# A LayerNorm, scan and ternary feed-forward layer on eight cores: weight visits reordered, down weights through two buffers, another load order into the last stage

**Profile.** How to read it: one execution, slowest core, us unless ns; L and a number is a source line. 1 busy time by engine, 2 the same in 40 slices (tenths; PEclk the granted TensorE clock), 3 DMA queues, 4 the chain that set the end, 5 groups by cost and what they waited for, 6 DMA issues and landing times.

```text
span 1879.2 us, 30188 instructions; the slowest of 8 cores (1845.2 to 1879.2 us)
## 1 busy us (share of the span) xinstructions
PE 1586.2 (84%) x8870; PEld 874.3 (47%) x8870; DVE 1260.6 (67%) x1798; ACT 887.8 (47%) x1232; POOL 498.1 (27%) x588
## 2 busy tenths in 40 slices
PE   5898759769588888989988988898982499999998
PEld 2343324334233333434433433343331388888887
DVE  5664568689876777777878787789754045554553
ACT  4675457446456666666756665656651200000000
POOL 0121122222112322322444454445432111101100
PEclk9998889889788999999999999999997799999999
DMA  9997566254535576666566676678679599998972
GB/s 305 296 287 213 151 196 225 89 178 155 188 63 123 102 145 133 144 142 127 105 121 149 137 150 112 131 139 155 122 144 230 108 168 169 174 197 169 180 163 80
DMA packets 316640, 298.90 MB, mean 159 GB/s; under 512 B 225088, under 2 KB 258112, under 8 KB 315968
## 3 DMA queue, kind: packets, MB, share of 16 engines
q1 hardware_dynamic: 295808, 244.39, 54.3%
q0 software_dynamic: 20096, 52.44, 14.8%
q10 hardware_dynamic: 576, 0.15, 0.0%
HBM read 177.35 MB, written 91.24 MB: 143 GB/s over the span
## 4 chain that ended last, share of the span: by engine, by line
PE 41%; DMA 20%; DVE 16%; issue 10%; POOL 5%; ACT 4%; SPq 4%; DVEq 1%; ACTq 0%; POOLq 0%
PE pb L1441 20%; PE pb L1395 14%; DMA scr_wd<-comb 9%; PE pb L1478 6%; DMA wds<-wdown 3%; SPq L467 2%; DMA xnT<-tr 2%; DVE hx L999 2%; POOL qtr L631 2%; DVE comb L847 1%; DMA slot<-wup 1%; DMA bc<-scr_dp 1%; DVE wds L840 1%; ACT H L1217 1%; DMA wast<-wattn 1%
## 5 line engine op out<-in xcount | busy, mean ns | idle before, releaser
L1395 PE MATMUL pb<-Wg,xc 128*128 128x512 fp8e4 x1792 | 482.7, 394 | 123.9 <-DVE H L872 57.9
L1395 PE MATMUL pb<-Wu,xc 128*128 128x512 fp8e4 x1792 | 476.9, 390 | 0.0
L1478 PE MATMUL pb<-xnT,Wa 128*128 128x512 bf16 x1536 | 355.9, 393 | 18.5 <-ACT sg L1271 13.4
L1395 PEld LDWEIGHTS pb<-Wg,xc 128*128 128x128 f16 x1792 | 174.6, 100 | 365.8 <-issue 183.5
L1395 PEld LDWEIGHTS pb<-Wu,xc 128*128 128x128 f16 x1792 | 179.9, 100 | 226.0 <-issue 25.7
L1441 PE MATMUL pb<-B,Wd 128*128 128x256 f16 x2048 | 233.4, 275 | 44.3 <-DVE o L945 22.5
L1217 ACT ACTIVATE H<-H,dxg 128x512 f32<-128x512 f32 x192 | 138.2, 720 | 271.3 <-DVE H L861 153.7
L631 POOL TENSOR_SCALAR qtr<-H 128x1024 f16<-128x1024 f32 x128 | 135.5, 1059 | 453.4 <-ACT H L1224 414.9
L1478 PEld LDWEIGHTS pb<-xnT,Wa 128*128 128x128 bf16 x1536 | 153.6, 101 | 206.6 <-issue 44.6
L1441 PEld LDWEIGHTS pb<-B,Wd 128*128 128x128 fp8e4 x2048 | 202.1, 99 | 70.7 <-issue 45.3
L1237 ACT ACTIVATE o<-pb 128x512 f32<-128x512 f32 x48 | 28.6, 597 | 360.2 <-PE pb L1441 351.2
(11 more groups left out here) (101 smaller groups left out, 1885.4 us busy)
## 6 DMA issues: line engine op xcount, KB each, us to landing
xin<-x SPq DMA_DIRECT2D x64, 512.0 KB, 7.1
wds<-wdown SPq DMA_DIRECT2D x64, 512.0 KB, 4.8
scr_q<-qtr SPq DMA_DIRECT2D x128, 256.0 KB, 4.3
slot<-wup SPq DMA_DIRECT2D x28, 1024.0 KB, 6.8
slot<-wgate SPq DMA_DIRECT2D x24, 1024.0 KB, 13.8
scr_hT<-hx POOLq DMA_DIRECT2D x64, 256.0 KB, 5.3
scr_hT<-xT POOLq DMA_DIRECT2D x64, 256.0 KB, 6.4
hy<-scr_hT POOLq DMA_DIRECT2D x64, 256.0 KB, 4.9
```

Of the source, the lines that this page charges most:

```text
L1395: mm = e.matmul(pb[bank][:], xc[i % 2][:, X_SIDE[p], c * 128:(c + 1) * 128], w[:, W_SIDE[p], c * 512:(c + 1) * 512], start=(c == 0 and p i ...
L1478: mm = e.matmul(bank[:], Wa[:, t * 1024 + c * 128:t * 1024 + (c + 1) * 128], xnT[b % 2][:, c, :], start=(c == 0), stop=(c == 7))
```

**Old kernel.**

| | before |
|---|---|
| time, median of 3 (lowest, highest), us | 1887.14 (1879.83, 1965.9) |
| profiled execution: time / its span, us | 1880.73 / 1879.2 |
| busy of the span: TensorE, VectorE, ScalarE, GpSimd | 84%, 67%, 47%, 27% |
| 600 to 900 us (rounds): TensorE busy in each 100 us | 92.16, 88.95, 88.01 |
| 1,200 to 1,300 us (rounds): TensorE, VectorE busy, us of 100 | 90.15, 82.64 |
| 1,400 to 1,500 us: TensorE busy of 100 us, granted clock | 43.47, 0.74 |
| 1,600 to 1,700 us (last stage): the same | 100.00, 1.00 |
| hidden maximum (L899), mean of one, ns | 2280 |

**Reference program.**

```python
xn = layernorm(x)
scan = linear_scan(sigmoid(xn @ Wg + bg) * tanh(xn @ Wv + bv), 0.001 + 0.998 * sigmoid(xn @ Wd + bd))
def weight_quant(w):                       # ternary, one scale for a matrix
    scale = 1 / clip(mean(abs(w)), 1e-5)
    return clip(round(w * scale), -1, 1) / scale
def act_quant(x):                          # 8 bits, one scale for a row
    scale = 127 / clip(max(abs(x), axis=-1), 1e-5)
    return clip(round(x * scale), -128, 127) / scale
bitlinear = lambda x, w: act_quant(x) @ weight_quant(w).T
h = silu(bitlinear(xn, w_gate)) * bitlinear(xn, w_up)      # 4,096 inner channels
out = x + scan + bitlinear(h, w_down)
```

**Patch.**

- The order of the visits to the gate and up units and the slots they use are new, and of the four sums over a pair of weight units, two follow the second unit's clip and the other two stand before the next clip.
- The down weights pass through two buffers: for the mean in 45 pieces of up to 736 columns, then in 64 pieces of 512 columns, two in a round. The scratch tensor's layout keeps the seven combinations of a block of columns together.
- On VectorE C11 stands ahead of the maximum of the round before; on ScalarE one activation (`silu` 11) moves ahead of two copies.
- The first token block's B is transposed in rounds 61 and 62 and the first two Wd are loaded in round 63; the second block's transposes stand between the stores of the last rows. Addresses change to suit. The first output step's order on ScalarE, VectorE and GpSimd changes too.

```diff
-        for g, k, u, j in ((0, 6, 8, 6), (1, 7, 9, 7), (2, 8, 10, 8), (3, 9, 11, 9), (4, 10, 4, 6), (5, 11, 5, 8),
-                           (6, 4, 6, 7), (7, 5, 7, 9)):
-            put(GATE, 1, g, k, load=False)
-            put(UP, 0, u, j)
-        for g, k, u, j in ((8, 10, 0, 7), (9, 11, 1, 9), (10, 6, 2, 10), (11, 8, 3, 11)):
+        for u, k in ((0, 6), (1, 7), (2, 8)):
+            put(GATE, 1, u, k, load=False)
+        for u, k, g, j in ((8, 6, 3, 9), (9, 7, 4, 10), (10, 8, 5, 11), (11, 9, 6, 4), (4, 10, 7, 5)):
+            put(UP, 0, u, k)
+            put(GATE, 1, g, j, load=False)
+        for u, k in ((5, 11), (6, 6), (7, 8)):
+            put(UP, 0, u, k)
+        for g, k, u, j in ((8, 9, 0, 7), (9, 10, 1, 11), (10, 6, 2, 9), (11, 8, 3, 10)):
             put(GATE, 1, g, k)
             put(UP, 0, u, j, keep=True)
-        for u, k in ((0, 7), (1, 9), (2, 10), (3, 11)):
+        for u, k in ((0, 7), (1, 11), (2, 9), (3, 10)):
             put(UP, 1, u, k, load=False)
-        for u, k in ((4, 9), (5, 10), (6, 11), (7, 9), (8, 10), (9, 11), (10, 10), (11, 11)):
+        for u, k in ((4, 11), (5, 9), (6, 10), (7, 11), (8, 10), (9, 11), (10, 10), (11, 11)):
             put(UP, 1, u, k)
...
+SUMS = [(736 * k, min(736, 32768 - 736 * k)) for k in range(45)]
...
-        wds = at("wds", [128, 1024], F32, 178176)
-        comb = at("comb", [128, 7, 256], FP8, 182272)
-
...
+        wsum = [at(f"wsum{j}", [128, 736], F32, 178176 + 2944 * j) for j in range(2)]
+        wds = [at(f"wds{j}", [128, 512], F32, 178176 + 2048 * j) for j in range(2)]
+        comb = [at(f"comb{j}", [128, 7, 128], FP8, 182272 + 896 * j) for j in range(2)]
+
+        Wd = [at(f"Wd{m}", [128, 16, 7, 128], FP8, o) for m, o in enumerate((24576, 67584, 86016, 100352))]
+        B11 = [at(f"B11_{j}", [128, 16, 256], F16, o) for j, o in enumerate((0, 114688))]
+        B12 = [at(f"B12_{j}", [128, 16, 256], F16, o) for j, o in enumerate((43008, 122880))]
+        B22 = [at(f"B22_{j}", [128, 16, 256], F16, o) for j, o in enumerate((8192, 131072))]
+        B21 = [at(f"B21_{j}", [128, 16, 256], F16, o) for j, o in enumerate((51200, 139264))]
+        T1 = [at(f"T1_{j}", [128, 16, 256], F16, o) for j, o in enumerate((16384, 147456))]
+        T2 = [at(f"T2_{j}", [128, 16, 256], F16, o) for j, o in enumerate((59392, 155648))]
...
+            def load_sum(k):
+                col, width = SUMS[k]
+                if k < 2:
                     e.wait_ge(dve_clip, 32)
+                else:
+                    e.wait_ge(act_dabs if k % 2 else dve_dabs, k // 2)
+                e.dma_start(out=wsum[k % 2][:, 0:width], in_=d_wd[:, col:col + width]).then_inc(wds_in[k % 2], 16)
+
+            def load_down(u):
+                if u < 2:
+                    e.wait_ge(dve_dabs, 23)
+                    e.wait_ge(act_dabs, 22)
+                else:
+                    e.wait_ge(dve_dclip, u - 1)
+                e.dma_start(out=wds[u % 2][:], in_=d_wd[:, u * 512:(u + 1) * 512]).then_inc(wds_in[u % 2], 16)
+
+            def store_down(u):
+                m, c = divmod(u, 16)
+                e.wait_ge(pool_dt, 4 * (u + 1))
+                e.dma_start(out=d_wq[m][:, c, :, :], in_=comb[u % 2][:]).then_inc(wd_out[u % 2], 16)
 
             def load_wd(m, rounds):
                 e.wait_ge(pe_p[3], 2 * rounds)
-                e.wait_ge(wd_out, 16 * 8 * (m + 1))
+                for j in range(2):
+                    e.wait_ge(wd_out[j], 16 * 8 * (m + 1))
                 e.dma_start(out=Wd[m][:], in_=d_wq[m]).then_inc(wd_in[m], 16)
...
-                if r == 3:
-                    load_down(0)
-                for k, (at_round, on_act) in enumerate(sums):
-                    if at_round == r and not on_act:
-                        load_down(k + 1)
+                if 4 <= r <= 25:
+                    load_sum(2 * r - 6)
                 if 30 <= r < 61:
-                    load_down(r + 3)
+                    load_down(2 * r - 58)
+                    load_down(2 * r - 57)
                 if r >= 5:
                     store_q(r - 5, 1)
+                if r == 61 or r == 62:
+                    e.wait_ge(pe_p[3], 2 * r)
+                if r == 61:
+                    turn_b(0, 0, 0, B11, b11_in)
+                    turn_b(0, 0, 1, B12, b12_in)
+                if r == 62:
+                    turn_b(0, 1, 1, B22, b22_in)
+                    turn_b(0, 1, 0, B21, b21_in)
+                if r == 63:
+                    load_wd(0, 63)
+                    load_wd(1, 63)
                 if 30 <= r <= 61:
-                    store_down(r - 30)
-                if r == 61:
-                    load_wd(0, 61)
-                    turn_b(0, 0, 0, B11, b11_in)
-                if r == 62:
-                    load_wd(1, 62)
-                    turn_b(0, 0, 1, B12, b12_in)
-                    turn_b(0, 1, 1, B22, b22_in)
-                if r == 63:
-                    e.wait_ge(pe_p[3], 2 * 63)
-                    turn_b(0, 1, 0, B21, b21_in)
+                    store_down(2 * r - 60)
+                    store_down(2 * r - 59)
...
+                if r == 3:
+                    load_sum(0)
+                    load_sum(1)
+                if 4 <= r <= 24:
+                    load_sum(2 * r - 5)
+                if r == 28:
+                    load_down(0)
+                    load_down(1)
 
             store_q(59, 0)
             store_q(59, 1)
...
                 store_q(r, 0)
                 store_q(r, 1)
+                if r == 60:
+                    e.wait_ge(hid[11], ROUNDS)
+                    e.wait_ge(hid[12], ROUNDS)
+                    e.wait_ge(hid[22], ROUNDS)
+                    turn_b(1, 0, 0, B11, b11_in)
+                elif r == 61:
+                    turn_b(1, 0, 1, B12, b12_in)
+                elif r == 62:
+                    turn_b(1, 1, 1, B22, b22_in)
+                else:
+                    turn_b(1, 1, 0, B21, b21_in)
             for dd in range(16):
                 b, j = divmod(dd, 2)
-                ahead = j == 0 and b + 1 < NB
+                ahead = j == 0 and 0 < b < NB - 1
                 if ahead:
...
+                    e.wait_ge(pe_p[4], ALL + 2 * b)
                     turn_b(b + 1, 0, 0, B11, b11_in)
                     turn_b(b + 1, 0, 1, B12, b12_in)
                 if dd:
                     store_y(4 * dd - 2)
                     store_y(4 * dd - 1)
                 if ahead:
-                    if b:
-                        e.wait_ge(pe_p[3], ALL + 2 * b)
+                    e.wait_ge(pe_p[3], ALL + 2 * b)
                     turn_b(b + 1, 1, 1, B22, b22_in)
...
-                if 30 <= r <= 61:
-                    down_weight_sums(r - 30)
                 if r >= 5:
                     hidden_row(r - 5, 1)
+                if 30 <= r <= 61:
+                    down_weight_sums(2 * r - 60)
+                    down_weight_sums(2 * r - 59)
...
+            for r in range(60, 62):
+                hidden_row(r, 0)
+                hidden_row(r, 1)
...
-                    weight_sums(v)
-
-            def weight_sums(v):
+                    weight_sums(v, 0)
+                if v + 1 == len(plan.units):
+                    weight_sums(v, 1)
+
+            def weight_sums(v, second):
...
+                if not second:
+                    e.wait_ge(dve_clip, plan.clip_no[v])
+                    e.tensor_tensor(t1, b12, b11, OP.subtract, saturate=False).then_inc(dve_wt, 1)
+                    e.wait_ge(dve_wt, k + 1)
+                    e.tensor_tensor(b12, b22, b12, OP.subtract, saturate=False).then_inc(dve_wt, 1)
+                else:
+                    e.wait_ge(dve_wt, k + 2)
+                    e.tensor_tensor(t2, b12, b11, OP.add, saturate=False).then_inc(dve_wt, 1)
+                    e.wait_ge(dve_wt, k + 3)
+                    e.tensor_tensor(t4, b21, t2, OP.subtract, saturate=False).then_inc(dve_wt, 1)
...
-            def down_round(k):
-                e.wait_ge(wds_in, 16 * (33 + k))
+            def down_round(u):
+                e.wait_ge(wds_in[u % 2], 16 * ((22 if u % 2 else 23) + u // 2 + 1))
                 e.wait_ge(dve_mscale, 15)
+                e.tensor_scalar(wds[u % 2][:], wds[u % 2][:], wsc[:, 16:17], MAGIC, OP.mult, OP.add).then_inc(dve_dround, 1)
+
+            def down_clip(u):
+                e.wait_ge(dve_dround, u + 1)
+                if u >= 2:
+                    e.wait_ge(wd_out[u % 2], 16 * (u // 2))
+                low = wds[u % 2][:].bitcast(I16).rearrange("p (q n two) -> p q n two", q=4, two=2)[:, :, :, 0]
+                e.tensor_scalar(comb[u % 2][:, 0:4, :], low, 1.0, -1.0, OP.min, OP.max,
+                                saturate=False).then_inc(dve_dclip, 1)
...
+                if 4 <= r <= 26:
+                    down_sum(2 * r - 8)
                 if 30 <= r <= 61:
-                    down_round(r - 30)
-                    down_clip(r - 30)
+                    down_round(2 * r - 60)
```

(107 more changed lines are left out.)

56 lines of the change are left out of this document (11 added, 45 removed).

**Outcome.** New time over old: 0.947, so faster.

The changed kernel took 1785.67 us (median of 4 runs, 1771.51 to 1797.0), the kernel before 1888.12 us (median of 4): a ratio of 0.947, with a 95% interval from 0.938 to 0.956. That is about 100 us less.

A forecast was written before the change was run, and what follows sets the result against it. The prediction took TensorE's waits for late inputs and for engines held by single buffers as the bound: 41 + 30 + 12 + 4 = 87 us off 1880.73 us, forecast 1795 us, range 1745 to 1845 us.

The forecast's parts named there:

- this mechanism: Rounds 4 to 26: ScalarE waits 28.0 us for the single staging buffer, TensorE 28.6 us for ScalarE; two buffers give minus 12 us.
- The way into the last stage: Between hidden rounds and down stage: three TensorE waits, 55.9 us, go; about 15 us of waiting stays; minus 41 us.
- the step that starts the second token block's transposes after the row stores of round 60: Into the down stage: starting the second B earlier helps remove the 22.51 us wait, within the minus 41 us.
- Rounds 30 to 61: Two buffers and C11 ahead of the maximum: minus 30 of the 38.6 us that VectorE's late C22 holds TensorE.
- The first stage: Reordered weight visits: minus 4 us, as how much of their waits lies on the path could not be seen.
- The rival that the kernel gets slower: Rounds lengthen (13 us), first two down weights hold TensorE 12 us longer; end about 1905 us; chance of slower 0.02.

**Why the prediction was right in its sum and wrong in its terms.**

The forecast of 1795 us held (1785.67 us) by luck: its sum of 87 us came near the measured 100 us because a term that was some 30 us too large stood against two that were together some 42 us too small. All kernels with single parts of the change ran with plain copies in place of the DMA transposes; with these the whole change took the kernel to 0.949 of the time before.

**The main cause.** The largest part of the gain that the runs can show is the change to the first pass over the down weights, which takes their mean magnitude from round 4 on: two staging buffers, one for VectorE and one for ScalarE, in place of one that both took in turn, and 45 pieces of up to 736 columns in place of 32 of 1,024. With this part alone the kernel before went to 0.980 of its time (0.969 to 0.992); with this part alone taken back the changed kernel went from 0.949 to 0.975 (on another chip than the 0.949, where three kernels with other parts taken back stood at 0.946 to 0.951). So it is 0.020 to 0.026 of a gain of about 0.05: two fifths to one half, 38 to 49 us, the lower of them uncertain by some 20 us. With one buffer a load can start only after the other engine's sum; on the slowest core ScalarE waited 28.0 us and VectorE 24.6 us for such loads between 560 and 960 us, and as both work in order, their copies and sums for the next product came late and TensorE stood still. Whether the second buffer or the other cut into pieces does it was not separated. The prediction named this mechanism and gave it 12 us of the 28.6 us for which TensorE waited. The size was off: rounds 0 to 29 fell by 31.8 us. TensorE's idle time there fell by 21.1 us, and the rest is the same matmuls running faster. In the trace of the changed kernel the granted clock is 1.00 (2.4 GHz) in an unbroken stretch, where four matmuls take 1.03 us and four groups of four 3.62 us, and 0.50 (1.2 GHz) after a wait of 4.88 us, where the next four groups take 6.39 us; so that wait cost some 2.8 us more than itself. "TensorE: Matmul & The Clock Gate" of the Trainium skill (section "What's actually happening") says that the clock follows how busy the engine has been; the trace agrees. The prediction counted waits at their own length alone.

**The way into the last stage: 41 us expected, 11 us found.** This was the largest term, and it failed in the step that starts the second token block's transposes after the row stores of round 60. From this step the prediction took it that nothing but the first down weights would hold TensorE, for about 15 us. That wait was foreseen well: 12.43 and 2.38 us. But the transposes now stand between the remaining row stores in the SyncE queue, and hold it for 21.16, 19.05 and 7.09 us ahead of the last two stores. ScalarE's copy of the second output step waits until all rows are stored, and TensorE waits 38.10 us for that copy (about 23 to 38 us on the eight cores). The three waits taken away had been 20.75, 12.67 and 22.51 us. The trace shows this chain by its releasers; a kernel with all row stores ahead of those transposes was not tried. Plain copies in place of the transposes didn't shorten the wait (35.5 us), as their issue held the queue as long.

**Rounds 30 to 61: 30 us expected, 33.6 us found, but not shown by what.** The size was right. The reason given was that two buffers, and the sum C11 ahead of the maximum in VectorE's order, take away the 56.1 us for which VectorE waits for its stores, and with it the 38.6 us for which TensorE waits for VectorE. The wait for the stores did fall, from 47.8 to 10.1 us in the same rounds. But by itself this wait did not cost the time: with the wait for the previous round's stores put back, four cores waited about 30 us for them and were no later than the others, and the kernel stood at 0.944. With the order of the engines undone (VectorE's maximum ahead of C11 again, ScalarE's activation behind its two copies) it stood at 0.940, and with the second pass back to one buffer at 0.950 (new layout of the scratch tensor) and 0.946 (old layout); none is measurably slower than the changed kernel's 0.949, though the last two were run on another chip than the changed kernel was. The stretches point to the layout, which the prediction named only as "one run per partition": with one buffer, rounds 29 to 61 took 439.8 us when the store wrote runs of 256 bytes and 423.9 us when it wrote one run of 1,792. That is one execution of each. Two parts undone together, and the order alone in the kernel before, were not run, so what gives these 33.6 us stays open.

**The first stage: 4 us expected, 26.7 us found.** The prediction set it aside because it couldn't see whether the waits lay on the path. They did: between steps 24 and 32 ScalarE waited 34.8 us for loads into weight slots, 0.3 us after the change, and the eight steps went from 73.6 to 55.2 us. With the old table of weight visits alone put back the first stage ended 15.6 us later, so the table gives more than half of the 26.7 us. The whole time doesn't show those 15.6 us (0.951 against 0.949 on another chip).

**The rival that the kernel gets slower** did not come. It said that two roundings and two clips in place of one each lengthen every one of 32 rounds by an estimated 0.4 us, and that the first down weights hold TensorE 12 us longer than the three waits of before. VectorE's busy time from round 29 to 61 did rise, from 373.58 to 394.37 us (about 0.65 us a round), but the rounds were shorter; and the first down weights held TensorE for 14.8 us in all.

**What to carry to other kernels.**

A staging buffer that two engines take in turn couples them where both work in order: each then waits for the other's work and for a load, and a third engine pays for it. One smaller buffer for each engine, with the work cut into smaller pieces, gave two fifths to half of this gain. A wait that is long in the profile need not be what costs the time: putting the wait of VectorE for its stores back cost no time that could be measured. Before a load is moved ahead of a store in one queue, look for who waits for the landing of that store, and count a wait of TensorE with the slow matmuls behind it.

**What was not expected of the hardware.**

Replacing 172 DMA transposes by plain copies of the same 256-byte pieces left the time of the kernel before at 1.002 (0.998 to 1.005): at this kernel's rate of use the transposes cost no more than copies. The same kernel took 1888 us on one chip and 1920 us on another, more than some parts of this change are worth; a part put back has to be compared with the changed kernel on the same chip.
